# Four of twelve weight chunks rounded and clamped in steps 64 to 66 of attention instead of in the loop

## The chip, the core and the metric

The kernel runs on one core of a Trainium2 chip. The metric is the device time of one execution in microseconds (us). Five engines work side by side, each on its own queue of instructions, and wait for one another on semaphores: TensorE (PE in the profile, its weight loads PEld), VectorE (DVE), ScalarE (ACT), GpSimd (POOL) and SyncE (SP), which issues DMAs.

## The reference

A block of cross-attention and a feed-forward with quantised weights, on x of 16 x 128 x 256 and a context of 16 x 128 x 128, in float32:

```
x = x + attention(layernorm(x), ctx, Wq, Wk, Wv, Wo, gq, gk)     # 16 heads of 128, q and k normed
x = x + ffn(layernorm(x), w_gate, w_up, w_down, ln_weight)

weight_quant(w):     s = 1 / clip(mean(|w|), 1e-5);   clip(round(w * s), -1, 1) / s
activation_quant(x): s = 127 / clip(max(|x|), 1e-5);  clip(round(x * s), -128, 127) / s
ffn: h = silu(q(x) @ q(w_gate)) * (q(x) @ q(w_up));  h = rms_norm(h) * ln_weight;  q(h) @ q(w_down)
```

The hidden width of the feed-forward is 1024. Each of the three weights is reduced to -1, 0 and 1 times one scale.

## The kernel before

Attention is cut into 64 steps, one for each of 16 batches and 4 groups of 4 heads. A step is a pipeline: in step s, TensorE makes q and k of group s, the sums and scores of groups 1 and 3 steps back, the output of the group 6 steps back and its projection 7 steps back; the other engines do the stages between. So attention reaches to step 71. `steps` (L332) writes every engine's queue by hand: steps 0 to 3 (`fill`) and 4 to 7 (`early`) straight, then a loop of 12 passes with four steps each (`step`, steps 8 to 55), then `drain` straight from step 56. From step 65 on, each `drain` step is followed by a step of the feed-forward (`ffn`), whose own loop runs after.

A step's work by engine, with the lines that the profile shows:
- TensorE: `q_product` (24 matmuls KQ<-hT,wqs; it waits for `qlo_ok` of the step before), sums of squares (L1388), k product, scores (SO<-kT,qhl), output (SO<-pT,cs), projection `e_product` (EB<-As,wvo).
- ScalarE: four exponentials with their sums (L721), three copies of q (L743, L745, L638), four squares of k (L761), the copy `o_high` (L776).
- VectorE: `p_sums` (L1016), `row_max` (L1058), `p_reciprocal` (L1042), `q_low` (L1076, which signals `qlo_ok`), `k_norm` (L1085), `biases` (L1094), `p_high` (L1155, a cast), `o_low` (L1161) and more.
- GpSimd: `q_square_low` (L530), `p_scaled` (L543), `kq_roots` (L553, a power on eight elements a partition), `p_low` (L565).

The feed-forward's weights lie in `stage` as 6144 floats a partition: gate in the first third, up in the second, down in the last. They are made ternary in 12 chunks of 512 columns, one in each pass of the loop. ScalarE rounds a chunk in place by adding a large constant (`ffn_round`, L709, ahead of the exponentials of the pass's first step, signal `wr_ok`). VectorE takes the constant off and clamps from below into a half-precision tile `tern`, which lies in `raw` (`ffn_clamp`, L1141, first step, signal `wcl_ok`), and clamps from above one step later (`ffn_ternary`, L1135, signal `wc_ok`). The feed-forward waits for all 12 before its first matmul (`AT_GU`, its step 2) and on GpSimd in its step 3, which overwrites `stage`.

Of the kernel before, what the change touches and what calls it, by code (L numbers as in the profile page):

```python
# [8 lines left out]
ACT = mybir.ActivationFunctionType  # L9
# [11 lines left out]
NT = B * G  # L21
# [28 lines left out]
FFN_AT = NT + AT_X - AT_GU - 1  # L50
F_CHUNKS = 12
FW = 3 * KT * FF // F_CHUNKS
PREP_AT = NT - 2
ROOTS_ON, CENTER_ON = 1, 2
LN_FIRST = (PREP_AT - AT_E - 1) // G
# [15 lines left out]
def build_program(nc, xP, ctxP, ctxT, wqP, wk, wvP, woP, gqkP, wgP, wuP, wdP, lnw, out):  # L71
    stack = ExitStack()
    with stack:
# [258 lines left out]
        def straight(step, lo, hi):  # L332
            for s in range(lo, hi):
                step(s // G, s % G)

        def steps(eng, fill, early, step, drain, ffn):

            straight(fill, 0, G)
            straight(early, G, 2 * G)
            with eng.Fori(2, 2 + F_CHUNKS) as b:  # L340
                for g in range(G):
                    step(b, g)
            straight(drain, G * (2 + F_CHUNKS), FFN_AT)
            for s in range(2 * G):
                if FFN_AT + s < NT + AT_E + 1:
                    drain((FFN_AT + s) // G, (FFN_AT + s) % G)
                ffn(s // G, s % G)
            with eng.Fori(2, B // G) as b:
                for g in range(G):
                    ffn(b, g)  # L350
            straight(ffn, B, B + AT_FO)
# [5 lines left out]
        def now(b, g):  # L357

            return G * b + g if isinstance(b, int) else -1
# [123 lines left out]
        def _(pool):  # L483
# [113 lines left out]
            def ffn(b, g):  # L597
                if now(b, g) == 0:
                    pool.wait_ge(wm_ok, 1)
                if now(b, g) == 3:  # L600
                    pool.wait_ge(lnr_in, 16)
                    pool.wait_ge(wc_ok, F_CHUNKS)
                if live(b, g, 3, B):
                    s, r = (g - 3) % 2, (g - 3) % SLOTS
                    need(pool, f_hh, b, g, 3)
# [20 lines left out]
                if now(b, g) == G + 2:  # L626
                    ffn_roots(1)

            steps(pool, fill, early, step, drain, ffn)


        @block.scalar
        def _(act):
# [71 lines left out]
            def ffn_round(b, g):  # L705
                if not isinstance(b, int) and g == 0:
                    c = bass.ds((b - 2) * FW, FW)
                    act.wait_ge(wscl_ok, 1)
                    act.activation(stage[:, c], stage[:, c], ACT.Copy,  # L709
                                   scale=winv[:, bass.ds(b - 2, 1)], bias=ROUND).then_inc(wr_ok, 1)  # L710

            def exponentials(b, g):
                if live(b, g, AT_X):
# [89 lines left out]

            def step(b, g):
                ffn_round(b, g)
                exponentials(b, g)
                q_pieces(b, g)
                k_squares(b, g)
                o_high(b, g)

            def drain(b, g):
                exponentials(b, g)
                q_pieces(b, g)
                k_squares(b, g)
                o_high(b, g)

            def ffn(b, g):
# [22 lines left out]
                if live(b, g, 3, B):  # L840
                    s, r = (g - 3) % 2, (g - 3) % SLOTS
                    need(act, f_hh, b, g, 3)
                    need(act, f_va2, b, g, 3, 4)
                    act.activation(hjunk[:, s, :], hh[:, s, :], ACT.Square, scale=FF ** -0.5,
                                   accum_out=hss[:, r, :]).then_inc(f_sq, 1)
                if live(b, g, AT_GU, B):
                    r = (g - AT_GU) % SLOTS
                    s = (g - AT_GU) % 2
                    if now(b, g) == AT_GU + 1:
                        act.wait_ge(plo_ok, NT)  # L850
                    need(act, f_g, b, g, AT_GU)
                    need(act, f_hh, b, g, AT_GU, 2)
                    need(act, f_cg, b, g, AT_GU)
                    act.activation(sil[s], KQ[:, :], ACT.Silu, scale=xcg[:, r, 0:1]).then_inc(f_sil, 1)
                if live(b, g, AT_T, B):
                    s = (g - AT_T) % 2
# [4 lines left out]
                if now(b, g) == 2 * G - 1:  # L861
                    act.wait_ge(f_nm, 2)

            steps(act, fill, early, step, drain, ffn)


        @block.vector
        def _(dve):
# [268 lines left out]
            def ffn_clamp(b, g):  # L1137
                if not isinstance(b, int) and g == 0:
                    c = bass.ds((b - 2) * FW, FW)
                    dve.wait_ge(wr_ok, b - 1)  # L1140
                    dve.tensor_scalar(tern[:, c], stage[:, c], -ROUND, -1.0, ALU.add, ALU.max).then_inc(wcl_ok, 1)  # L1141

            def residual(b, g):
                if (g - AT_E) % G == G - 1 and live(b, g, AT_E):
                    bb = batch(b, g, AT_E)
                    need(dve, e_ps, b, g, AT_E)
                    dve.scalar_tensor_tensor(out=xs[:, bb, :], in0=EB[:, 0:DM], scalar=osc[:, 0:1],
                                             in1=xs[:, bb, :], op0=ALU.mult, op1=ALU.add).then_inc(x1_ok, 1)
# [55 lines left out]
            def step(b, g):  # L1204
# [13 lines left out]
                p_high(b, g)  # L1218
                o_low(b, g)

            def drain(b, g):
                k_high(b, g)
                q_norm(b, g)
# [6 lines left out]
                x1_stats(b, g)  # L1230
                variances_first(b, g)
                k_low(b, g)
                p_high(b, g)
                residual(b, g)
                o_low(b, g)
# [63 lines left out]
                    dve.scalar_tensor_tensor(out=hh[:, s, :], in0=TM[:, :], scalar=xcg[:, r, 1:2], in1=sil[s],  # L1299
                                             op0=ALU.mult, op1=ALU.mult).then_inc(f_hh, 1)  # L1300

            steps(dve, fill, early, step, drain, ffn)


        @block.tensor
        def _(te):
# [204 lines left out]
            def ffn(b, g):  # L1511
# [4 lines left out]
                    for s in (exp_ok, olo_ok):  # L1516
                        te.wait_ge(s, NT)
                if now(b, g) == AT_GU:
                    te.wait_ge(wc_ok, F_CHUNKS)
                    for s in (klo_ok, qlo_ok, qse_ok, nb_ok, pss_ok, kse_ok):  # L1520
                        te.wait_ge(s, NT)
                if now(b, g) == AT_DN:
                    te.wait_ge(x1_ok, B)
                if live(b, g, AT_GU, B):
                    s = (g - AT_GU) % 2
# [28 lines left out]
                                        start=j == 0, stop=j == FJ - 1)  # L1554
                    ins.then_inc(f_y, 1)

            steps(te, fill, early, step, drain, ffn)


_OUT = (B, SQ, DM)  # L1560
# [31 lines left out]
```

## Time and profile before

| | us |
|---|---|
| median of 3 runs | 460.64 (459.96 to 461.10) |
| the profiled execution | 461.22 |
| its span, first to last instruction | 459.4 |
| busy in the span: DVE, ACT, PE, POOL | 423.5, 421.8, 399.0, 386.8 |

How the span divides: the set-up with steps 0 to 7 to about 82 us, the loop to 319, the rest of attention to about 384, the feed-forward to the end, with an overlap of the last two from about 366. The numbers of the profile are one execution's; "idle before" of a row is the time in which the engine stood ahead of it, with what ended that.

### The profile page before, as it was taken

How to read it: one execution, taken by the hardware profiler on the slowest of the kernel's cores; microseconds unless marked ns; L12 is line 12 of the kernel's file. 1: busy time of each engine (PE TensorE's matmuls, PEld its weight loads, DVE VectorE, ACT ScalarE, POOL GpSimd, SP SyncE). 2: the span in 40 equal slices, each digit the busy share in tenths (PEclk: the TensorE clock that was granted, in tenths of full speed). 3: DMA queues.
4: the chain of work that ended last, by engine and by line, in shares of the span. 5: the costliest groups of instructions: out<-in, count | busy, mean ns of one | idle time of the engine just before them, and what ended most of it. 6: DMA issues, size and time to landing. Idle time of an engine off the chain costs nothing.

```text
span 459.4 us, 14672 instructions
## 1 busy us (share of the span) xinstructions
PE 399.0 (87%) x4462; PEld 311.7 (68%) x4462; DVE 423.5 (92%) x1245; ACT 421.8 (92%) x1460; POOL 386.8 (84%) x360
## 2 busy tenths in 40 slices
PE   0447976899999999999999999999999679788885
PEld 0336755588788878878788787888887546555553
DVE  3889999799999999999999999999999868999995
ACT  3688999899999999999999999999999589899972
POOL 2127676699999999999999999999999967888882
PEclk9998999899999999999999999999999999999999
DMA  8941853347445444444544544554666531000011
GB/s 291 429 193 25 294 96 71 70 94 160 100 105 115 110 98 112 112 107 101 113 109 97 114 113 93 115 114 92 116 107 103 116 70 24 11 25 34 23 36 58
DMA packets 140238, 50.18 MB, mean 109 GB/s; under 512 B 135856, under 2 KB 137904, under 8 KB 139312
## 3 DMA queue, kind: packets, MB, share of 16 engines
q1 hardware_dynamic: 139920, 48.78, 42.8%
q10 hardware_dynamic: 288, 1.05, 0.6%
q8 instruction: 13, 0.21, 0.2%
q14 instruction: 17, 0.14, 0.1%
HBM read 14.16 MB, written 2.10 MB: 35 GB/s over the span
## 4 chain that ended last, share of the span: by engine, by line
PE 53%; DVE 17%; POOL 13%; issue 11%; ACT 3%; DMA 2%; POOLq 0%; DVEq 0%; SPq 0%; ACTq 0%
PE KQ L386 17%; PE EB L386 14%; PE SO L386 14%; PE TK L386 4%; POOL rkq L553 3%; POOL phl L565 2%; POOL stage L607 2%; DVE ham L1242 2%; POOL work L543 2%; DMA stage<-in_wqP 2%; PE TM L1388 2%; POOL qshl L530 2%; POOL hrr L613 1%; DVE work L897 1%; DVE wqs L956 1%
## 5 line engine op out<-in xcount | busy, mean ns | idle before, releaser
L553 POOL TENSOR_TENSOR rkq<-kqe,negh 128x8 f32<-128x8 f32 x65 | 107.0, 1646 | 13.4 <-DVE kqe L1085 13.2
L721 ACT ACTIVATE work<-SO,nbias,rkq 128x128 f32<-128x128 f32 x256 | 111.7, 527 | 0.8 <-DVE kqe L1085 0.6
L386 PE MATMUL KQ<-hT,wqs 128*128 (+1 forms) x1536 | 101.9, 224 | 11.6 <-DVE qhl L1076 8.4
L386 PEld LDWEIGHTS KQ<-hT,wqs 128*128 128x128 f16 x1536 | 93.9, 100 | 18.4 <-issue 13.8
L386 PE MATMUL EB<-As,wvo 128*128 128x256 f16 x768 | 95.4, 274 | 0.2 <-issue 0.2
L530 POOL TENSOR_TENSOR qshl<-work,qshl 128x512 f16<-128x512 f32 x64 | 74.5, 1165 | 19.9 <-ACT work L745 19.9
L386 PEld LDWEIGHTS EB<-As,wvo 128*128 128x128 f16 x768 | 75.6, 99 | 23.0 <-issue 0.8
L565 POOL TENSOR_TENSOR phl<-work,phl 128x512 f16<-128x512 f32 x64 | 74.1, 1158 | 5.6 <-DVE phl L1155 5.4
L543 POOL TENSOR_TENSOR work<-work,rinv 128x512 f32<-128x512 f32 x64 | 66.6, 1040 | 4.1 <-DVE rinv L1042 4.1
L721 ACT ACTIVATION_READ_ACCUMULATOR work<-SO,nbias,rkq 128x1 f32 x256 | 62.1, 245 | 0.0
L386 PEld LDWEIGHTS SO<-kT,qhl 128*128 128x128 f16 x768 | 47.2, 97 | 18.3 <-issue 12.0
L386 PE MATMUL SO<-kT,qhl 128*128 128x128 f16 x768 | 53.3, 219 | 6.0 <-ACT work L721 6.0
L386 PE MATMUL SO<-pT,cs 128*128 128x512 f16 x192 | 52.5, 383 | 4.8 <-DVE wvo L1161 3.6
L776 ACT ACTIVATE wvo<-SO 128x512 f16<-128x512 f32 x64 | 49.1, 767 | 6.1 <-PE SO L386 6.0
L638 ACT ACTIVATE qhl<-KQ,gcol 128x512 f16<-128x512 f32 x64 | 50.9, 795 | 0.0
L743 ACT ACTIVATE qshl<-KQ 128x512 f16<-128x512 f32 x64 | 46.0, 719 | 2.6 <-PE KQ L386 2.5
L607 POOL TENSOR_TENSOR stage<-work,raw 128x1024 f32<-128x1024 f32 x16 | 37.9, 2368 | 11.1 <-DVE work L1299 11.1
L1076 DVE SCALAR_TENSOR_TENSOR qhl<-KQ,gcol,qhl 128x512 f16<-128x512 f32 x64 | 47.2, 738 | 0.0
L745 ACT ACTIVATE work<-KQ 128x512 f32<-128x512 f32 x64 | 44.1, 690 | 0.0
L1161 DVE SCALAR_TENSOR_TENSOR wvo<-SO,wvo 128x512 f16<-128x512 f32 x64 | 43.7, 683 | 0.0
L1058 DVE TENSOR_REDUCE TM<-SO 128x4 f32<-128x512 f32 x59 | 40.1, 680 | 1.3 <-PE SO L386 0.8
L761 ACT ACTIVATE kjunk<-KQ 128x128 f16<-128x128 f32 x128 | 37.7, 449 | 0.0
(158 smaller groups left out, 908.9 us busy)
## 6 DMA issues: line engine op xcount, KB each, us to landing
xs<-in_xP SPq DMA_DIRECT2D x4, 512.0 KB, 21.2
stage<-in_wqP SPq DMA_DIRECT2D x4, 512.0 KB, 10.8
wvo<-in_woP SPq DMA_DIRECT2D x1, 2048.0 KB, 18.1
out<-wqs SPq DMA_DIRECT2D x16, 128.0 KB, 1.7
raw<-in_ctxT ACTq DMA_DIRECT2D x1, 1024.0 KB, 6.5
wvo<-in_wvP SPq DMA_DIRECT2D x1, 1024.0 KB, 13.7
raw<-in_ctxP SPq DMA_DIRECT2D x1, 1024.0 KB, 20.0
kT<-khl SPq DMA_TRANSPOSE x64, 2.7
```

The lines of the kernel that those rows point to most:

```text
L386: last = matmul(out, lhsT=left(i), rhs=right(j), start=start and n == 0, stop=stop and n == 2)
L530: pool.tensor_tensor(qshl[:, s, 1, :], qsq[:, s, :], qshl[:, s, 0, :], ALU.subtract).then_inc(qslo_ok, 1)
L543: pool.tensor_tensor(heads(pn[:, s, :]), heads(pe[:, s, :]), spread(rinv[:, s, :], SKV), ALU.mult).then_inc(pn_ok, 1)
L553: pool.tensor_tensor(rkq[:, g % 4, :], kqe[:, g % 2, :], negh[:, 0:2 * HG], ALU.pow).then_inc(root_ok, 1)
L565: pool.tensor_tensor(phl[:, s, 1, :], pn[:, s, :], phl[:, s, 0, :], ALU.subtract).then_inc(plo_ok, 1)
L607: pool.tensor_tensor(hw[:, s, :], hh[:, s, :], lnr, ALU.mult).then_inc(f_hw, 1)
L638: return act.activation(o, i, ACT.Copy, scale=s)
L721: ins = act.activation(pe[:, s, c], SB[:, c], ACT.Exp, scale=rkq[:, (g - AT_X + 1) % 4, HG + h:HG + h + 1], bias=nbias[:, s, h:h + 1], acc ...
L743: act.activation(qshl[:, s, 0, :], QB, ACT.Square, scale=SQ_SHIFT)
L745: act.activation(qsq[:, s, :], QB, ACT.Square, scale=SQ_SHIFT).then_inc(qsq_ok, 1)
L776: act.activation(ohl[:, s, 0, :], OB, ACT.Copy, scale=O_SHIFT).then_inc(ohi_ok, 1)
L1076: dve.scalar_tensor_tensor(out=qhl[:, g, 1, :], in0=QB, scalar=gcol[:, 0:1], in1=qhl[:, g, 0, :], op0=ALU.mult, op1=ALU.subtract).then_inc ...
```

## The change

The loop is split in two: eight passes (`GU_CHUNKS`) with a chunk each, which cover gate and up, and four passes of the same four steps without one. ScalarE and VectorE get a function `plain` for the second loop; TensorE and GpSimd use the same `step` in both. The four chunks of the down weights are rounded on ScalarE in `drain` steps 64 and 65, two in each, and clamped on both sides on VectorE in steps 65 and 66. TensorE's wait for `wc_ok` is cut to eight chunks ahead of the gate and up products and a wait for twelve stands ahead of the down product (`AT_DN`). GpSimd's wait for the chunks goes by `wcl_ok`, and ScalarE has two waits for `wcl_ok` ahead of the first writes that may touch the last third of `stage`.

```diff
+GU_CHUNKS = 2 * F_CHUNKS // 3
+LATE_ROUND = {NT: (8, 10), NT + 1: (10, 12)}
+LATE_CLAMP = {NT + 1: (8, 10), NT + 2: (10, 12)}
...
-            with eng.Fori(2, 2 + F_CHUNKS) as b:
+            with eng.Fori(2, 2 + GU_CHUNKS) as b:
                 for g in range(G):
                     step(b, g)
+            with eng.Fori(2 + GU_CHUNKS, 2 + F_CHUNKS) as b:
+                for g in range(G):
+                    plain(b, g)
...
-                    pool.wait_ge(wc_ok, F_CHUNKS)
+                    pool.wait_ge(wcl_ok, F_CHUNKS)
...
+            def rounded(i):
+
+                act.activation(stage[:, i * FW:(i + 1) * FW], stage[:, i * FW:(i + 1) * FW], ACT.Copy,
+                               scale=winv[:, i:i + 1], bias=ROUND).then_inc(wr_ok, 1)
+
+            def late_rounds(b, g):
+                for i in range(*LATE_ROUND.get(now(b, g), (0, 0))):
+                    rounded(i)
...
             def drain(b, g):
                 exponentials(b, g)
+                late_rounds(b, g)
                 q_pieces(b, g)
...
+                    if now(b, g) == 3:
+                        act.wait_ge(wcl_ok, F_CHUNKS)
...
+                    if now(b, g) == AT_GU:
+                        act.wait_ge(wcl_ok, F_CHUNKS)
...
+            def late_clamps(b, g):
+                for i in range(*LATE_CLAMP.get(now(b, g), (0, 0))):
+                    c = slice(i * FW, (i + 1) * FW)
+                    dve.wait_ge(wr_ok, i + 1)
+                    dve.tensor_scalar(tern[:, c], stage[:, c], -ROUND, -1.0, ALU.add, ALU.max).then_inc(wcl_ok, 1)
+                for i in range(*LATE_CLAMP.get(now(b, g), (0, 0))):
+                    c = slice(i * FW, (i + 1) * FW)
+                    dve.wait_ge(wcl_ok, i + 1)
+                    dve.tensor_scalar(tern[:, c], tern[:, c], 1.0, None, ALU.min).then_inc(wc_ok, 1)
...
                 k_low(b, g)
+                late_clamps(b, g)
                 p_high(b, g)
...
                 if now(b, g) == AT_GU:
-                    te.wait_ge(wc_ok, F_CHUNKS)
+                    te.wait_ge(wc_ok, GU_CHUNKS)
...
                 if now(b, g) == AT_DN:
+                    te.wait_ge(wc_ok, F_CHUNKS)
                     te.wait_ge(x1_ok, B)
```

On ScalarE, steps 64 to 66 (the exponentials of a step, L721 before and L736 now, open each) read before:

```order
L721 ACTIVATE work,TM<-SO,nbias,rkq 128x128 x4
L776 ACTIVATE wvo<-SO 128x512
L721 ACTIVATE work,TM<-SO,nbias,rkq 128x128 x4
L776 ACTIVATE wvo<-SO 128x512
L830 ACTIVATE wqs<-xs,fnm,fvar 128x256
L721 ACTIVATE work,TM<-SO,nbias,rkq 128x128 x4
```

and now:

```order
L736 ACTIVATE work,TM<-SO,nbias,rkq 128x128 x4
L720 ACTIVATE stage<-stage,winv 128x512 x2
L791 ACTIVATE wvo<-SO 128x512
L736 ACTIVATE work,TM<-SO,nbias,rkq 128x128 x4
L720 ACTIVATE stage<-stage,winv 128x512 x2
L791 ACTIVATE wvo<-SO 128x512
L849 ACTIVATE wqs<-xs,fnm,fvar 128x256
L736 ACTIVATE work,TM<-SO,nbias,rkq 128x128 x4
```

Two rounds of a chunk stand between the exponentials and `o_high` in each of the steps 64 and 65.

On VectorE, step 65 from its `p_sums` to the cast `p_high` of step 66, before (the rows on xam, xcl and xsc are the feed-forward's first step):

```order
L1016 TENSOR_SCALAR pss<-TM 128x4
L1058 TENSOR_REDUCE TM<-SO 128x4
L1042 RECIPROCAL rinv<-pss 128x4
L1094 SCALAR_TENSOR_TENSOR nbias<-TM,rkq 128x4
L1155 CAST phl<-work 128x512
L1161 SCALAR_TENSOR_TENSOR wvo<-SO,wvo 128x512
L1262 TENSOR_REDUCE xam<-wqs 128x1
L1270 TENSOR_SCALAR xcl<-xam 128x1
L1284 RECIPROCAL xsc<-xcl 128x1
```

and now, from the same place on, with the first rows of step 66's clamps after the rows left as they were:

```order
L1117 SCALAR_TENSOR_TENSOR nbias<-TM,rkq 128x4
L1170 TENSOR_SCALAR raw<-stage 128x512 x2
L1174 TENSOR_SCALAR raw<-raw 128x512 x2
L1188 CAST phl<-work 128x512
L1194 SCALAR_TENSOR_TENSOR wvo<-SO,wvo 128x512
L1311 TENSOR_REDUCE xam<-wqs 128x1
L1319 TENSOR_SCALAR xcl<-xam 128x1
L1333 RECIPROCAL xsc<-xcl 128x1
L1039 TENSOR_SCALAR pss<-TM 128x4
L1081 TENSOR_REDUCE TM<-SO 128x4
L1065 RECIPROCAL rinv<-pss 128x4
L1117 SCALAR_TENSOR_TENSOR nbias<-TM,rkq 128x4
```

Two clamps and two minima stand between `biases` (nbias) and `p_high` (phl) in step 65, and the same four again behind the last row shown, in step 66.

## Rows read from the trace of the kernel before

**Rows 1.** One loop pass: us, busy PE, PEld, DVE, ACT, POOL; clock, DMA, GB/s
```profile
259.90:279.60 19.70, 19.70 (x252) 16.01 (x250) 19.30 (x61) 19.70 (x83) 19.50 (x18) 1.00 0.47 107
```

**Rows 2.** Timeline of PE, two heads of steps: start us, us, instructions merged
```profile
278.65 1.48 PE L386 MATMUL EB<-As,wvo 128*128 128x256 f16 x12
280.10 1.67 PE L386 MATMUL KQ<-hT,wqs 128*128 x24
...
283.77 1.47 PE L386 MATMUL EB<-As,wvo 128*128 128x256 f16 x12
285.08 1.50 PE L386 MATMUL KQ<-hT,wqs 128*128 x24
```

**Rows 3.** Line L386 from 280.0 to 281.9: register operations of PE's sequencer
```profile
L386 PEldq FUSED_REGOPS  x4: 46/46/46, 280.0 to 280.4; - x4
```

**Rows 4.** Timeline of DVE around the head of a pass with a chunk
```profile
279.22 0.74 DVE L1076 SCALAR_TENSOR_TENSOR qhl<-KQ,gcol,qhl 128x512 f16<-128x512 f32 x1
...
286.14 0.42 DVE L1141 TENSOR_SCALAR raw<-stage  x1
286.47 0.42 DVE L1155 CAST phl<-work 128x512 f16<-128x512 f32 x1
...
290.89 0.28 DVE L1135 TENSOR_SCALAR raw<-raw  x1
```

**Rows 5.** Waits in the loop, 101.7 to 319: us in total, times, longest
```profile
PEld KQ L386 <- issue: 2.6, 11, 0.3
POOL qshl L530 <- ACT work L745: 2.4, 11, 0.4
```

**Rows 6.** Timeline of POOL in the same pass
```profile
285.51 1.63 POOL L553 TENSOR_TENSOR rkq<-kqe,negh 128x8 f32<-128x8 f32 x1
```

**Rows 7.** Timeline of ACT in the same pass: the round of a chunk
```profile
279.75 0.86 ACT L709 ACTIVATE stage<-stage,winv  x1
```

**Rows 8.** Timeline of ACT, `o_high` of steps 64 and 65 [idle before <-releaser]
```profile
362.11 0.60 ACT L776 ACTIVATE wvo<-SO 128x512 f16<-128x512 f32 x1 [1.66 <-PE SO L386]
...
367.04 0.60 ACT L776 ACTIVATE wvo<-SO 128x512 f16<-128x512 f32 x1 [2.68 <-PE SO L386]
```

**Rows 9.** Timeline of DVE, steps 65 and 66
```profile
368.73 0.43 DVE L1155 CAST phl<-work 128x512 f16<-128x512 f32 x1 [1.73 <-POOL work L543]
...
370.77 0.70 DVE L1058 TENSOR_REDUCE TM<-SO 128x4 f32<-128x512 f32 x1 [0.23 <-PE SO L386]
...
372.70 0.43 DVE L1155 CAST phl<-work 128x512 f16<-128x512 f32 x1 [1.03 <-POOL work L543]
```

**Rows 10.** Timeline of POOL, steps 64 to 66
```profile
366.54 1.15 POOL L565 TENSOR_TENSOR phl<-work,phl 128x512 f16<-128x512 f32 x1
367.65 1.04 POOL L543 TENSOR_TENSOR work<-work,rinv 128x512 f32<-128x512 f32 x1
...
371.63 1.04 POOL L543 TENSOR_TENSOR work<-work,rinv 128x512 f32<-128x512 f32 x1 [1.02 <-DVE rinv L1042]
```

**Rows 11.** Timeline of DVE at 82 us: `k_norm`, from SBUF to SBUF
```profile
82.23 1.02 DVE L1085 TENSOR_SCALAR kqe<-kss,epsk 128x4 f32<-128x4 f32 x1 [0.18 <-ACT kjunk L761]
```

**Rows 12.** Timeline of POOL at the same time
```profile
82.06 1.16 POOL L565 TENSOR_TENSOR phl<-work,phl 128x512 f16<-128x512 f32 x1 [1.62 <-DVE phl L1155]
```

**Rows 13.** Group of `k_norm` over the whole execution: busy us, mean ns
```profile
L1085 DVE TENSOR_SCALAR kqe<-TM,epsk 128x4 f32<-128x4 f32 x56 | 12.2, 218 | 1.8 <-ACT kjunk L761 1.5
```

**Rows 14.** Timeline of PE: the output product of step 67
```profile
374.26 0.81 PE L386 MATMUL SO<-pT,cs 128*128 128x512 f16 x3 [1.30 <-DVE wvo L1161]
```

**Rows 15.** Columns as in rows 1, 82 to 89.4 us
```profile
82.00:86.00 4.00, 2.22 (x37) 1.63 (x35) 2.34 (x6) 3.38 (x13) 2.80 (x2) 1.00 0.29 66
86.00:89.40 3.40, 3.40 (x17) 1.90 (x15) 3.27 (x12) 3.40 (x17) 3.06 (x3) 0.50 0.02 5
```

**Rows 16.** Timeline of PE: the hole ahead of 86 us
```profile
85.32 0.85 PE L386 MATMUL SO<-kT,qhl 128*128 128x128 f16 x12 [1.78 <-ACT work L721]
```

More of the change, by code:

```diff
@@ L334, in straight, with steps @@
                 step(s // G, s % G)
-        def steps(eng, fill, early, step, drain, ffn):
+        def steps(eng, fill, early, step, plain, drain, ffn):
             straight(fill, 0, G)
             straight(early, G, 2 * G)
-            with eng.Fori(2, 2 + F_CHUNKS) as b:
+            with eng.Fori(2, 2 + GU_CHUNKS) as b:
                 for g in range(G):
                     step(b, g)
+            with eng.Fori(2 + GU_CHUNKS, 2 + F_CHUNKS) as b:
+                for g in range(G):
+                    plain(b, g)
             straight(drain, G * (2 + F_CHUNKS), FFN_AT)
@@ L627, in ffn @@
                     ffn_roots(1)
-            steps(pool, fill, early, step, drain, ffn)
+            steps(pool, fill, early, step, step, drain, ffn)
         @block.scalar
@@ L805, in step, with plain @@
                 ffn_round(b, g)
+                plain(b, g)
+            def plain(b, g):
                 exponentials(b, g)
@@ L862, in ffn @@
                     act.wait_ge(f_nm, 2)
-            steps(act, fill, early, step, drain, ffn)
+            steps(act, fill, early, step, plain, drain, ffn)
         @block.vector
@@ L1219, in step, with plain @@
                 o_low(b, g)
+            def plain(b, g):
+                x1_stats(b, g)
+                p_sums(b, g)
+                q_norm(b, g)
+                k_high(b, g)
+                p_reciprocal(b, g)
+                row_max(b, g)
+                q_low(b, g)
+                k_norm(b, g)
+                biases(b, g)
+                k_low(b, g)
+                residual(b, g)
+                p_high(b, g)
+                o_low(b, g)
             def drain(b, g):
@@ L1300, in ffn @@
                                              op0=ALU.mult, op1=ALU.mult).then_inc(f_hh, 1)
-            steps(dve, fill, early, step, drain, ffn)
+            steps(dve, fill, early, step, plain, drain, ffn)
         @block.tensor
@@ L1555, in ffn @@
                     ins.then_inc(f_y, 1)
-            steps(te, fill, early, step, drain, ffn)
+            steps(te, fill, early, step, step, drain, ffn)
 _OUT = (B, SQ, DM)
```

## Prediction

> **What bounds the kernel now.** I read the stages first: busy time by stretch shows one pass of the attention loop (four steps, 19.56 us) with TensorE and ScalarE busy all the time, VectorE and GpSimd 98% and 99% [rows 1]. Such a balance says nothing of what a freed engine is worth; that is in the pass itself. TensorE's timeline there reads as bursts without a hole, but the burst that opens a pass differs from the others. The twelve EB matmuls ahead of it start at 278.65 and it starts at 280.10, 1.45 us later; in the next step the same two rows are 1.31 us apart. It then takes 1.67 us where the burst of the next step takes 1.50 [rows 2]. So the head of a pass costs 0.14 + 0.17 = 0.31 us. Its cause stands in two rows. The four register operations that set that burst's addresses run at 280.0 to 280.4, between the matmuls [rows 3]; and `q_product` waits for `qlo_ok`, which VectorE's L1076 gives at 279.22 + 0.74 = 279.96 [rows 4], just before. TensorE's queue stood at this wait, so the register operations could not run ahead of the array. Over eleven passes the waits sum to 2.6 us for the weight loads of these bursts, and to 2.4 us for GpSimd's L530 on ScalarE's L745, 0.24 and 0.22 us a pass [rows 5].
>
> VectorE and ScalarE are late at the head because of what a pass carries beside attention: the round L709 on ScalarE (0.86 us [rows 7]) ahead of the exponentials, the clamp L1141 (0.42 us, 0.33 to the next start) and the minimum L1135 (0.28 us) on VectorE [rows 4]. In the steps after attention's products have ended (from step 64, about 358 us) another thing bounds: a chain that goes back and forth between VectorE and GpSimd, in which each engine has holes.
>
> **What the change takes out.** Passes 9 to 12 lose a round, a clamp and a minimum each: 0.86 us on ScalarE and 0.42 + 0.28 = 0.70 us on VectorE. TensorE's own work stays, so a pass can gain no more than its head, 0.31 us. VectorE has to be about 0.3 us earlier at L1076 for that, and 0.70 less work (0.33 + 0.20 of it in starts) is enough. The head of pass 9 still stands behind pass 8, which has a chunk; the heads of passes 10, 11 and 12 gain: 3 x 0.31 = 0.93 us if TensorE sets the pace, 3 x 0.22 = 0.66 if GpSimd's wait does. I take 0.8 us. Bounds: 4 x 0.31 = 1.24 above, 0 below if the head stays as it is. The second loop has a setup of its own; the rows of the existing heads bound it by 0 and 0.31 us, and I take 0, since it stands at the head of pass 9 that I give no gain.
>
> **What the change puts in.** ScalarE gets two rounds in step 64 and two in step 65, 2 x 0.86 = 1.72 us each, behind the exponentials. The copy `o_high` behind them stood idle 1.66 us in step 64 and 2.68 us in step 65 before its matmul ended [rows 8]. Cost at most 0.06 us; I take 0, and if that cover were gone the price would be 1.72 a step. VectorE gets two clamps and two minima in steps 65 and 66, between `biases` (L1094) and `p_high` (L1155): 2 x 0.33 + 2 x 0.20 = 1.06 us in starts (the minimum's 0.28 less 0.08 of overlap), 1.40 by whole durations. Behind them in the queue wait `p_high` and, through it, GpSimd's `p_low`; `o_low` and, through it, the next output matmul. `p_high` stood idle for GpSimd's L543, 1.73 us in step 65 and 1.03 us in step 66 [rows 9]. By this cover alone step 65 costs nothing and step 66 between 1.06 - 1.03 = 0.03 and 1.40 - 1.03 = 0.37 us.
>
> The cover has a fault: while VectorE is idle here, GpSimd is streaming. Its L565 runs 366.54 to 367.69, L543 367.65 to 368.69, and in step 66 L543 371.63 to 372.67 [rows 10], just where the clamps would run. In the loop this never happens: clamp and `p_high` run at 286.14 to 286.89 [rows 4], inside GpSimd's L553 (285.51 to 287.14, eight elements a partition [rows 6]), and keep their usual times. Where a small operation of VectorE between two SBUF tiles met GpSimd's 512-element L565, it did not: L1085 took 1.02 us and ended at 83.25, GpSimd's L565 at 83.22 [rows 11, 12]. The 56 of its group in the loop and the drain take 0.22 us in the mean [rows 13]. So it stood until about 0.19 us before GpSimd's end. The clamps are that kind of operation (512 elements in 0.33 us), so I let them and GpSimd's L565 and L543 go one after the other.
>
> Here a rule weighs in. The Trainium skill, page "SBUF — State Buffer", section "Who interferes with whom", says that VectorE's two-port modes (tensor_scalar and casts among them) and GpSimd share a pair of ports, held for the whole instruction by whichever starts first. By the rule alone the cast inside L553 would have been held up too, which rows 4 and 6 do not show; the collision in rows 11 and 12 is as the rule has it. With the rule the sum is the one that follows, without it the first rival's.
>
> Step 65: the hole ahead of `p_high` opens at 368.73 - 1.73 = 367.00, and starts lie some 0.08 before the end of the instruction ahead, so the clamps may start at 366.92 but get in when L565 lets go, at about 367.51. From there 1.06 us of VectorE and 1.05 - 0.19 = 0.86 us of L543 share one way: 367.51 + 1.92 = 369.43, where `p_high` stood at 368.73: +0.70. Of this the hole of 0.23 us ahead of L1058 [rows 9] takes up a part, which leaves 0.47 at step 66. Step 66: the hole opens at 372.70 - 1.03 = 371.67, so the clamps start at 371.59 + 0.47 = 372.06, L543 at about the same time: 372.06 + 1.92 = 373.98 against 372.70: +1.28. Whichever goes first, some of the last part overlaps; I take 1.2 us. Bounds: 0.03 (no collision) and 1.5 (nothing taken up by the hole). It reaches the end: `o_low` behind `p_high` frees TensorE's output product, which waited 1.30 us for it [rows 14] and starts the run of matmuls of the feed-forward.
>
> The other edits have one answer: the waits on `wcl_ok` and `wc_ok` find their counts reached some us before, the feed-forward's first matmul needs eight chunks, which the loop has made, and no DMA moves.
>
> **Sum.** -0.8 + 1.2 = +0.4 us. The profiled execution took 461.22 us (span 459.4 and 1.8 around it), 0.58 above the median 460.64 of the runs. On its own time the sum is 461.6; on the median 461.0 us. About 0.3%, 1.4 us, is what a measurement here can tell from no change, so I forecast no change.
>
> **Rivals.**
> 1. The clamps run beside GpSimd at their usual speed. For: the cast in L553 does; the profile has no clamp beside a 512-element GpSimd operation. Against: rows 11 and 12. Then only 0.03 to 0.37 is paid: 460.64 - 0.8 + 0.1 = 459.9 us (459.4 to 460.2).
> 2. The change doesn't bring what it takes out: the heads stay late, because another input of L1076 or the register operations themselves set them. For: all four engines sit within 2% of full in the loop, so the next limit is near. Against: VectorE's slack of 0.53 us is larger than the 0.31 asked. Then the drain's price stands alone, 460.64 + 1.2 = 461.8 us, up to 462.1 with the second loop's setup.
> 3. Slower: TensorE's clock. The granted clock was 0.50 (1.2 GHz) at 86.0 to 89.4, after TensorE had been busy 2.22 of 4.00 us [rows 15], with one hole of 1.78 us in it [rows 16]. In the drain the output product of step 67 has waited 1.30 us; with the collision it waits 1.30 + 1.2 = 2.5 us, longer than that hole. If the clock falls there, 3.4 us at half speed lose 1.7 us, in the run of matmuls that opens the feed-forward: 461.0 + 1.7 = 462.7 us. Against: the clock stayed at full (2.4 GHz) across all holes of the drain so far. It decides only if both collisions come as priced, so that this hole grows by the whole 1.2 us.
>
> **Chances.** Forecast 0.50 at 461.0 (460.5 to 461.5); rival 1 0.20; rival 2 0.17; rival 3 0.13. The range leaves out rival 3 and little else: 459.5 to 462.2. Faster by over 0.3% (below 459.3): the low tail of rival 1, 0.05. Slower by over 0.3% (above 462.0): rival 3 and the upper end of rival 2, 0.18. Within: 0.77.
>
> **What would show it.** In the profile after: the burst that opens passes 11 and 12 1.31 us behind EB and 1.50 long, as in other steps, and GpSimd's wait for L745 gone there (else rival 2). ScalarE's `o_high` of steps 64 and 65 still waiting for TensorE. In steps 65 and 66 a clamp or GpSimd's L543 shown far over 0.42 and 1.04 us, and `p_high` about 0.7 and 1.2 us behind its place (else rival 1). Granted clock 1.00 from 90 us to the end (else rival 3). Wrong altogether I would be if the second loop stalls at its entry, or if the drain holds a slack further on that takes the delay up.

## The result, and the profile after

The changed kernel takes 462.77 us in the median of 20 runs (460.45 to 465.78); the kernel before, run on the same chip, 460.68 us (459.68 to 463.02). The ratio is 1.005, 95% interval 1.0033 to 1.0067: 2.1 us, 0.5%, slower. A ratio, here and below, is an estimate from the single runs of both kernels, not the quotient of the two medians; one run of the kernel before on a later chip, at 689.61 us with a granted clock of 0.577, is left out of it. Forecast was 461.0 us, no change, within 459.5 to 462.2: the median lies above the range, and the direction is the one that had 0.18.

The profiled execution of the changed kernel took 461.01 us (span 459.2), at the low end of its runs and even 0.2 us below the profiled execution before. That is no contradiction, and it is the first thing to clear up. The execution shown before had TensorE at 0.50 at 86.0 to 89.4 us [rows 15]; this one had not, and its first loop pass takes 21.57 us in place of 23.08, 1.5 us less, far ahead of anything that the change touches. So two profiles must be compared stage by stage, from a common mark. I take the start of the last q burst (step 63): everything ahead of it is fill and loop, everything behind it drain and feed-forward.

The heads of the plain passes, in TensorE's and VectorE's timeline of the changed kernel (start us, duration us, then the instruction; idle time and releaser in brackets):

```profile
277.21 1.47 PE L392 MATMUL EB<-As,wvo 128*128 128x256 f16 x12
278.56 1.69 PE L392 MATMUL KQ<-hT,wqs 128*128 x24
...
283.56 1.50 PE L392 MATMUL KQ<-hT,wqs 128*128 x24
```

```profile
267.20 0.70 DVE L1081 TENSOR_REDUCE TM<-SO 128x4 f32<-128x512 f32 x1 [0.29 <-PE SO L392]
...
272.01 0.70 DVE L1081 TENSOR_REDUCE TM<-SO 128x4 f32<-128x512 f32 x1 [0.36 <-PE SO L392]
...
274.51 0.47 DVE L1180 SCALAR_TENSOR_TENSOR xs<-EB,osc,xs 128x256 f32 x1
...
275.83 0.41 DVE L1032 BATCH_NORM_STATS2 st<-xs  x1
...
277.10 0.67 DVE L1081 TENSOR_REDUCE TM<-SO 128x4 f32<-128x512 f32 x1
277.68 0.74 DVE L1099 SCALAR_TENSOR_TENSOR qhl<-KQ,gcol,qhl 128x512 f16<-128x512 f32 x1
```

They answer to [rows 2, 4]. The burst starts 1.35 us behind EB (1.45 before, 1.31 in other steps) and still takes 1.69 us (1.67 before, 1.50 elsewhere). VectorE's L1099, on which it waits, ends 277.68 + 0.74 = 278.42, 1.21 us behind the start of EB, where before L1076 ended at 1.31. So the freed VectorE came 0.10 us earlier and no more. With less to do it now stands idle at the row maxima (L1081) of the two steps ahead, waiting for TensorE's scores, 0.29 and 0.36 us. At the head itself the row maximum does not wait. Between the last waiting row maximum and the head stand two operations that only the last step of a pass has: the residual L1180 (0.39 us to the next start) and the statistics L1032 (0.34).

The drain, in the timelines of VectorE, GpSimd, ScalarE and TensorE, answering to [rows 8 to 10, 14]:

```profile
365.35 2.18 DVE L1170 TENSOR_SCALAR raw<-stage 128x512 f16<-128x512 f32 x2
367.44 0.48 DVE L1174 TENSOR_SCALAR raw<-raw 128x512 f16<-128x512 f16 x2
367.85 0.41 DVE L1188 CAST phl<-work 128x512 f16<-128x512 f32 x1
...
370.38 1.60 DVE L1170 TENSOR_SCALAR raw<-stage 128x512 f16<-128x512 f32 x2
371.89 0.48 DVE L1174 TENSOR_SCALAR raw<-raw 128x512 f16<-128x512 f16 x2
372.30 0.41 DVE L1188 CAST phl<-work 128x512 f16<-128x512 f32 x1
```

```profile
364.90 1.16 POOL L571 TENSOR_TENSOR phl<-work,phl 128x512 f16<-128x512 f32 x1
366.02 1.22 POOL L549 TENSOR_TENSOR work<-work,rinv 128x512 f32<-128x512 f32 x1
...
370.42 1.27 POOL L549 TENSOR_TENSOR work<-work,rinv 128x512 f32<-128x512 f32 x1 [0.70 <-DVE rinv L1065]
```

```profile
361.28 0.60 ACT L791 ACTIVATE wvo<-SO 128x512 f16<-128x512 f32 x1 [1.25 <-PE SO L392]
...
365.40 0.60 ACT L791 ACTIVATE wvo<-SO 128x512 f16<-128x512 f32 x1 [0.66 <-PE SO L392]
```

```profile
369.65 1.47 PE L392 MATMUL EB<-As,wvo 128*128 128x256 f16 x12
370.99 0.41 PE L1589 MATMUL TK<-ident_f,wqs 128*128 128x128 f32 x2
373.85 0.81 PE L392 MATMUL SO<-pT,cs 128*128 128x512 f16 x3 [2.45 <-DVE wvo L1194]
```

A pair of clamps takes 2.18 and 1.60 us where the loop has 0.42 for one. The four of them alone, by the view of that line:

```profile
L1170 DVE TENSOR_SCALAR raw<-stage x4: 417/1128/1264, 365.3 to 370.7; 128x512 f16<-128x512 f32 x4
```

One (0.42 us) met nothing; the others lasted 1.00 to 1.26. GpSimd's product L549 took 1.22 and 1.27 us at the two places where it met a clamp; its other 62 executions in this trace stay within 1.06. In step 66 the order can be read off: a clamp at 370.38, then GpSimd's L549 to 370.42 + 1.27 = 371.69, then the second clamp, which ends 371.97. The two engines take turns. The holes of `p_high` [rows 9] are gone, and the output product of step 67 waits 2.45 us where it waited 1.30 [rows 14]. ScalarE's rounds cost nothing: `o_high` still waits for TensorE behind them.

From the starts of TensorE's bursts, for the profiled executions without fill ahead of the loop (us; step 40 to 56 is the distance from the head of pass 9 to the first step of the drain, four passes; the end is the start of the last instruction):

```
                             step 40     step 63 to     step 63
                             to 56       output of 67   to the end
before                       78.15       21.40          106.51
after                        77.88       22.62          107.93
after, second execution      77.95       22.61          107.92
after, third execution       77.88       22.62          109.36
loop split alone             77.80       21.39          107.37
drain's work alone           78.14       22.61          109.71
clamps in another form       77.96       23.69          109.03
clamps that read PSUM        77.88       21.87          107.17
after, step 67's hole filled 77.90       22.64          107.96
after, four holes filled     77.96       22.62          107.93
```

So the loop gives 0.19 to 0.35 us, and the drain takes 1.22 us in every execution of the changed kernel. Behind the output product of step 67 stands a remainder. It is 0.2 us in each of these kernels that has both halves of the change, and larger where TensorE's clock fell behind this place: in the third execution, in the drain's work alone, and in the loop split alone, which has its output product on time but the clock at 0.53 in the mean from 448.6 to 452.2 us.

### The profile page after: what moved, and what is told of

The parts are those of the page before. It is cut to its first block, busy times and chain, and to the rows that moved or that the text cites. A ratio compares the mean times of both kernels' runs of the same rounds, so it can differ in the third digit from the quotient of the medians.

```text
span 459.2 us, 14666 instructions
## 1 busy us (share of the span) xinstructions
PE 399.5 (87%) x4462; PEld 311.8 (68%) x4462; DVE 425.5 (93%) x1245; ACT 422.7 (92%) x1460; POOL 387.3 (84%) x360
## 4 chain that ended last, share of the span: by engine, by line
POOL 28%; PE 27%; DVE 18%; issue 17%; ACT 7%; DMA 2%; POOLq 1%; DVEq 0%; SPq 0%; ACTq 0%
POOL rkq L559 9%; PE KQ L392 8%; PE EB L392 7%; PE SO L392 7%; POOL phl L571 6%; POOL work L549 5%; POOL qshl L536 4%; POOL stage L613 2%; ACT work L736 2%; DVE ham L1291 2%; DMA stage<-in_wqP 2%; PE TK L392 2%; POOL hrr L619 1%; DVE work L1348 1%; DVE wqs L979 1%
## 5 line engine op out<-in xcount | busy, mean ns | idle before, releaser
L736 ACT ACTIVATE work<-SO,nbias,rkq 128x128 f32<-128x128 f32 x256 | 111.2, 516 | 2.0 <-DVE nbias L1117 1.4
L571 POOL TENSOR_TENSOR phl<-work,phl 128x512 f16<-128x512 f32 x64 | 74.2, 1160 | 7.0 <-DVE phl L1188 7.0
L549 POOL TENSOR_TENSOR work<-work,rinv 128x512 f32<-128x512 f32 x64 | 67.1, 1048 | 3.4 <-DVE rinv L1065 3.4
L736 ACT ACTIVATION_READ_ACCUMULATOR work<-SO,nbias,rkq 128x1 f32 x256 | 59.2, 234 | 0.0
L1099 DVE SCALAR_TENSOR_TENSOR qhl<-KQ,gcol,qhl 128x512 f16<-128x512 f32 x64 | 47.2, 738 | 0.0
L758 ACT ACTIVATE qshl<-KQ 128x512 f16<-128x512 f32 x64 | 44.9, 701 | 1.4 <-PE KQ L392 1.3
L1081 DVE TENSOR_REDUCE TM<-SO 128x4 f32<-128x512 f32 x59 | 40.4, 684 | 4.2 <-PE SO L392 3.7
```

Of the source, the lines that this page charges most:

```text
L549: pool.tensor_tensor(heads(pn[:, s, :]), heads(pe[:, s, :]), spread(rinv[:, s, :], SKV), ALU.mult).then_inc(pn_ok, 1)
L571: pool.tensor_tensor(phl[:, s, 1, :], pn[:, s, :], phl[:, s, 0, :], ALU.subtract).then_inc(plo_ok, 1)
L736: ins = act.activation(pe[:, s, c], SB[:, c], ACT.Exp, scale=rkq[:, (g - AT_X + 1) % 4, HG + h:HG + h + 1], bias=nbias[:, s, h:h + 1], acc ...
L758: act.activation(qshl[:, s, 0, :], QB, ACT.Square, scale=SQ_SHIFT)
L1099: dve.scalar_tensor_tensor(out=qhl[:, g, 1, :], in0=QB, scalar=gcol[:, 0:1], in1=qhl[:, g, 0, :], op0=ALU.mult, op1=ALU.subtract).then_inc ...
```

## The experiments

**Which half costs the time.** The yardstick is the changed kernel itself, once more and unedited:

> The changed kernel once more, as the yardstick of this chip and for the trace of a second execution. Theory A (two clamps of the drain go one after the other with GpSimd, +1.2 us in every execution, and on top of it TensorE's clock falls to 0.50 in the drain in part of the executions): +1.5 to +2.5 us on the kernel before in the median, at least +1.0 at the low end of the runs; the mean granted clock of the runs differs from run to run and the slower ones have the lower clock. Theory B (the second loop or the code behind it costs the time): the same median, but no relation to the granted clock. Theory C (no cost beyond the collision): +0.9 us.

Measured 463.24 us (460.88 to 466.13) against 460.79 before on the same chip, ratio 1.007 (1.0043 to 1.0097). Theory C falls: the median is 2.45 us above. The profiled execution was again the shortest of its six. That slower runs have the lower granted clock came true in part. Of all 35 runs of the changed kernel, the five with a mean clock of 0.992 took 460.4 to 461.0 us, and the 13 above 463.5 us all have 0.984 to 0.988; but ten with 0.962 to 0.970 lie between, at 462.0 to 463.4, so the mean clock alone does not give the time. The loop split alone, with no late work:

```diff
-LATE_ROUND = {NT: (8, 10), NT + 1: (10, 12)}
-LATE_CLAMP = {NT + 1: (8, 10), NT + 2: (10, 12)}
+LATE_ROUND = {}
+LATE_CLAMP = {}
```

> The loop split alone: eight passes with a chunk, four without, and nothing in the drain. The last four chunks are neither rounded nor clamped (their columns hold a constant instead, written by one transfer in step 12), so a third of the weights of the feed-forward is missing from the result. Theory A: -0.2 to -0.4 us on the kernel before, the plain passes 0.09 us shorter each as in the trace of the changed kernel, and the spread of the kernel before. Theory B: +1 to +2 us, as the changed kernel. My prediction's working would have -0.8.

Measured 460.59 us (459.61 to 463.43), ratio 1.0002 (0.9983 to 1.0021). The four plain passes gained 0.35 us in its trace. The kernel leaves the last four chunks out. The second loop costs nothing that shows, and theory B falls. The other half: the kernel before with its twelve-pass loop, and the drain's work a second time.

```diff
             def drain(b, g):
                 exponentials(b, g)
+                late_rounds(b, g)
...
                 k_low(b, g)
+                late_clamps(b, g)
                 p_high(b, g)
```

The rounds go to a scratch tile; the clamps and minima rewrite chunks 8 to 11 with the values that they have.

> The kernel before with its loop of twelve passes, and the four rounds (to a scratch tile), clamps and minima of chunks 8 to 11 done a second time in steps 64 to 66 where the change puts them. Theory A: +1.2 us from the collision, and with the clock's falls +2 to +2.5 us in the median; p_high of steps 65 and 66 0.7 and 1.2 us later against the same step 64. Theory B: within 0.3 us of the kernel before.

Measured 463.63 us (461.10 to 466.26), ratio 1.006 (1.0035 to 1.0085): 2.8 us, all of the loss (2.45 on this chip); that it is more fits what the loop no longer gives, but lies within the spread. Its trace has 22.61 us to the output product, as the changed kernel, and it caught what rival 3 had described (TensorE's timeline, and busy time by stretch with the granted clock in the third column from the end):

```profile
377.08 1.06 PE L389 MATMUL SO<-pT,cs 128*128 128x512 f16 x3 [2.44 <-DVE wvo L1185]
377.93 2.77 PE L389 MATMUL EB<-As,wvo 128*128 128x256 f16 x12
380.49 1.24 PE L1532 MATMUL KQ<-raw,wqs 128*128 128x512 f16 x4
```

```profile
373.00:377.40 4.40, 1.96 (x17) 1.41 (x15) 4.37 (x12) 3.50 (x12) 2.43 (x2) 1.00 0.28 63
377.40:380.90 3.50, 3.50 (x16) 2.13 (x14) 2.45 (x10) 2.70 (x4) 2.54 (x4) 0.51 0.33 75
```

Behind the hole of 2.44 us the clock is at 0.50 for 3.4 us; the twelve EB matmuls take 2.77 us in place of 1.47, and the feed-forward's second gate product starts 30.14 us behind step 63's burst, where it is 28.48 in the changed kernel's first two executions: 1.66 us for the fall.

**What the clamps collide with.** First another form of the same clamp, with a column of -1 as a second tensor:

```diff
-dve.tensor_scalar(tern[:, c], stage[:, c], -ROUND, -1.0, ALU.add, ALU.max).then_inc(wcl_ok, 1)
+dve.scalar_tensor_tensor(out=tern[:, c], in0=stage[:, c], scalar=-ROUND,
+                         in1=negone[:, :].to_broadcast([P, FW]),
+                         op0=ALU.add, op1=ALU.max).then_inc(wcl_ok, 1)
```

> The changed kernel with that other form of the four clamps and nothing else. Theory A: the hole ahead of the output product of step 67 shrinks from 2.45 to 1.3 to 1.8 us; the collision's 1.22 us goes but for 0.5 at most, and the falls of the clock behind that hole with it: median 460.3 to 461.2 us, the kernel before within 0.5 us. If any VectorE operation between two SBUF tiles collides: +2 us on the kernel before, as the changed kernel.

Measured 464.85 us (461.83 to 467.31), ratio 1.0096 (1.0058 to 1.0134). My expectation was wrong: this form collides too, and for longer. VectorE and GpSimd in its drain:

```profile
365.07 2.78 DVE L1172 SCALAR_TENSOR_TENSOR raw<-stage,negone 128x512 f16<-128x512 f32 x2
...
370.70 2.13 DVE L1172 SCALAR_TENSOR_TENSOR raw<-stage,negone 128x512 f16<-128x512 f32 x2
```

```profile
365.81 1.50 POOL L551 TENSOR_TENSOR work<-work,rinv 128x512 f32<-128x512 f32 x1
...
370.74 1.54 POOL L551 TENSOR_TENSOR work<-work,rinv 128x512 f32<-128x512 f32 x1 [0.70 <-DVE rinv L1067]
```

GpSimd's product, 1.04 us alone, takes 1.50, and the output product of step 67 is 2.29 us late instead of 1.22: the turns are longer because the instructions are (the one clamp that met nothing took 0.68 us, where the first form's took 0.42). A third kernel went back to the first form and took SBUF away from the reading side. The rounds write to PSUM banks that are free after step 63 (that of chunk 11 moves to step 66, as it takes a bank that chunk 8 has used):

```diff
-LATE_ROUND = {NT: (8, 10), NT + 1: (10, 12)}
+LATE_ROUND = {NT: (8, 10), NT + 1: (10, 11), NT + 2: (11, 12)}
...
+        LATE_BANK = {8: KQ[:, 0:GW], 9: QB, 10: TKf, 11: KQ[:, 0:GW]}
-act.activation(stage[:, i * FW:(i + 1) * FW], stage[:, i * FW:(i + 1) * FW], ACT.Copy,
+act.activation(LATE_BANK[i], stage[:, i * FW:(i + 1) * FW], ACT.Copy,
...
-dve.tensor_scalar(tern[:, c], stage[:, c], -ROUND, -1.0, ALU.add, ALU.max).then_inc(wcl_ok, 1)
+dve.tensor_scalar(tern[:, c], LATE_BANK[i], -ROUND, -1.0, ALU.add, ALU.max).then_inc(wcl_ok, 1)
```

> The changed kernel with the four late rounds written into PSUM banks that are free by then instead of back into their SBUF columns (chunk 11's in step 66), so that the clamps read PSUM and write SBUF; the minima stay between two SBUF tiles. Theory A, in the form that VectorE is held up where it reads SBUF at two streams' width while GpSimd streams: the clamps take 0.55 to 0.65 us each beside GpSimd and GpSimd's product keeps 1.04; only the minima wait. p_high of step 65 +0.2 and of step 66 +0.5 us in all (0.76 and 1.22 to 1.24 in the changed kernel); the output product of step 67 0.5 us behind its place instead of 1.2. If a clamp that writes SBUF collides whatever it reads: 1.2 us or more as before, with clamps of over 1 us.

```profile
365.16 1.28 DVE L1176 TENSOR_SCALAR raw<-KQ 128x512 f16<-128x512 f32 x2
366.36 0.94 DVE L1180 TENSOR_SCALAR raw<-raw 128x512 f16<-128x512 f16 x2
...
369.83 0.68 DVE L1176 TENSOR_SCALAR raw<-TK 128x512 f16<-128x512 f32 x1
370.43 0.68 DVE L1176 TENSOR_SCALAR raw<-KQ 128x512 f16<-128x512 f32 x1
```

```profile
365.91 1.04 POOL L550 TENSOR_TENSOR work<-work,rinv 128x512 f32<-128x512 f32 x1
...
369.87 1.04 POOL L550 TENSOR_TENSOR work<-work,rinv 128x512 f32<-128x512 f32 x1 [0.79 <-DVE rinv L1071]
```

```profile
372.98 0.81 PE L393 MATMUL SO<-pT,cs 128*128 128x512 f16 x3 [1.76 <-DVE wvo L1200]
```

Each clamp now takes 0.68 us, slower than 0.42 alone, but beside GpSimd, whose product is back at 1.04. Only the minima, which still go from SBUF to SBUF, waited once (0.94 for two, 0.48 elsewhere). The output product is 0.47 us late, where 0.5 was expected. Measured 461.13 us (459.88 to 462.10) against 460.09, ratio 1.0013 (0.9993 to 1.0033). The collision is shown for these operations: a clamp of VectorE that reads and writes SBUF, in either form, and GpSimd's 512-element operations go one after the other; read from PSUM, the same clamp does not. It does not hold for everything that VectorE reads from SBUF and writes there. In the drain of the changed kernel the feed-forward's reduction L1311 runs wholly inside GpSimd's L571, and neither is held up: all 16 executions of L1311 run beside a GpSimd operation of 512 or 1024 elements and take 0.40 to 0.41 us, and L571 takes its usual 1.16:

```profile
368.79 0.40 DVE L1311 TENSOR_REDUCE xam<-wqs 128x1 f32<-128x256 f32 x1
```

```profile
368.34 1.16 POOL L571 TENSOR_TENSOR phl<-work,phl 128x512 f16<-128x512 f32 x1 [1.10 <-DVE phl L1188]
```

**TensorE's clock.** Idle products in the holes keep TensorE busy without changing what it computes. In the drain of the changed kernel:

```diff
+FILL_AT = {(NT, 's'): 5, (NT + 1, 's'): 3, (NT + 2, 's'): 6, (NT + 3, 'o'): 9}
...
+                    for _ in range(n):
+                        te.matmul(KQ[:, 0:GW], lhsT=cTs[:, 0, 0:SKV], rhs=wks[:, 0, 0:GW], start=True, stop=True)
```

> The changed kernel with 23 idle products on TensorE in the holes of the drain (5, 3 and 6 ahead of the scores of steps 64, 65 and 66, 9 ahead of the output product of step 67; 128x512, into a PSUM bank that nothing uses there; about 0.21 us each at full clock, less than the hole each stands in). Theory A: the clock stays at full from 350 us on in every execution, so the slower runs go: median +0.7 to +1.2 us on the kernel before, and less spread. If the clock of the drain has nothing to do with it: the changed kernel's median, +2 us, or more where the idle products come in the way.

Measured 462.47 us (460.62 to 464.19) against 463.24 for the changed kernel on that chip: 0.8 us less, as the theory's direction has it, though the intervals of the two ratios overlap (1.0016 to 1.0061 and 1.0043 to 1.0097), and still 1.7 above the kernel before, more than the 0.7 to 1.2 expected. Its profiled execution had the clock down at 39.0 to 45.8 and 86.8 to 90.2 us, ahead of the loop's second pass, and nowhere in the drain. So there are falls that have nothing to do with the change, and the next kernels filled the holes ahead of the loop as well.

```diff
+FILL_AT = {(1, 'q'): 14, (2, 'a'): 14, (7, 'f'): 9, (8, 's'): 13,
...
             straight(early, G, 2 * G)
+            straight(step, 2 * G, 3 * G)
```

> The kernel before with idle products on TensorE (128x256 into PSUM banks that nothing reads there, about 0.11 us each) in its holes ahead of the loop (14 and 14 in steps 1 and 2, 9 in step 7, 13 in step 8), and 10, 6 + 5, 11 and 8 in steps 64 to 67; the first pass of the loop is written out so that step 8 can have its own. Theory A: the spread of the kernel before (459.5, about 461.3 and about 463 us) comes from stretches at 0.50 that fall at 43 or at 86 us in part of the executions and cost 2.2 and 1.7 us each; without them all runs lie within 0.7 us of the low end: median 459.3 to 460.0, that is -0.8 to -1.5 us on the kernel before. If the spread has another cause, the same three levels remain.

> The changed kernel with the same idle products ahead of the loop, and 10, 6, 11 and 18 in steps 64 to 67. Theory A: the clock's part of the change is gone and the collision's stays: +1.0 to +1.3 us on the same kernel without the change (1.22 in the drain, 0.2 behind it, -0.3 in the loop), and as little spread; about 460.6 us. If the excess of the changed kernel over its own trace (2.1 us in the median where the trace has 1.1) is not TensorE's clock: +2 us here too.

> The last kernel with the four clamps of the drain written in another form, scalar_tensor_tensor with a column of -1 as second tensor (10 idle products instead of 18 ahead of the output product of step 67). Theory A with the form as cause: the clamps take 0.55 to 0.65 us each beside GpSimd's 1.04 and nothing is held up; step 65 costs nothing, step 66 0.5 us at most: 0.7 to 1.2 us below the last kernel, about 459.6 us. If any VectorE operation between two SBUF tiles collides: p_high as late as there or later, and the time the same or up to 0.5 us more.

The kernel before so filled: 461.02 us (460.70 to 462.15); the changed one: 461.23 (460.49 to 462.61); the other form of clamp: 463.10 (462.22 to 463.34); the kernel before without fill, on that chip, 460.30 (459.28 to 463.45). The spread shrinks from 4.2 to 1.5 us, which speaks for the clock as the source of the levels of the kernel before. Its runs do not show it by their mean clock: those at 0.993 lie anywhere from 459.3 to 463.2 us. The totals missed: the idle products ahead of step 2's products began in a stretch at 0.50 (39.2 to 42.6 us; TensorE of the filled kernel before; at 0.11 us each they would take 1.5 us), and the work behind them starts at 43.85 us, where it started at 43.15 before, with the q burst ahead of both at 38.69:

```profile
42.07 1.95 PE L1474 MATMUL SO<-wks,ident 128*128 128x256 f16 x14
43.85 1.03 PE L1312 MATMUL SO<-wvo 128*128 128x256 f32 x4
```

The pair of totals therefore does not price the change (0.2 us where the drain of the two traces differs by 22.62 - 21.46 = 1.16; the filled kernel before reaches step 8 1.1 us later in its trace, at 81.85 us against 80.73). Fill in steps 7 and 8 alone did better:

```diff
+FILL_AT = {(7, 'f'): 9, (8, 's'): 13}
```

The last of the three that follow has the drain's fill as well.

> The kernel before with 9 and 13 idle products on TensorE in the holes of steps 7 and 8 alone, the first pass of the loop written out. Theory A: the stretch at 0.50 that falls at 86 us in part of the executions (1.65 us there) is gone, the one at 43 us (2.2 us) stays: most runs at 459.3 to 460.2 us, a few at 461.5 to 462.5; median 0.3 to 0.9 us below the kernel before. If the idle products cost more than they save: above it.

> The changed kernel with the same two edits. Theory A: the drain's 1.22 us and 0.2 behind it less 0.3 in the loop on the same kernel without the change, and in part of the executions 1.5 us more where the clock falls behind the hole of step 67: low end +1.1, median +1.1 to +2.0 us on it. If the change adds to the falls ahead of the loop and not to those of the drain: the low end as far off, but no levels 1.5 us above the others.

> The last kernel with idle products in the drain too (10, 6 and 11 ahead of the scores of steps 64 to 66, 18 of 0.11 us ahead of the output product of step 67). Theory A: the low end stays at +1.1 us on the kernel without the change and the upper levels of the last kernel go: median +1.0 to +1.3. If they stay, the falls behind the hole are not what sets them.

460.51 us (459.27 to 461.89) for the kernel before, 462.05 (460.29 to 463.15) for the changed one, 461.26 (460.60 to 462.75) with the drain filled too. The change costs 1.02 us at the low end and 1.54 in the median; filling the drain takes 0.8 of the median away and adds 0.3 at the low end, with overlapping intervals again (1.0009 to 1.0048 without, 1.0006 to 1.0039 with). The gain expected of the fill itself (0.3 to 0.9 below the kernel before, 460.09 on that chip) did not come. Last, only the hole that grew:

```diff
+FILL_AT = {(NT + 3, 'o'): 9}
```

> The changed kernel with nine idle products on TensorE (128x512, 0.21 us each at full clock) ahead of the output product of step 67, where it waits 2.45 us, and nowhere else. If the falls behind this hole make the rest: low end as the changed kernel's (460.5 to 461.0), median 0.6 to 1.2 us below it on the same chip, no run above 464.5. If the falls lie elsewhere in the drain or ahead of the loop: the same median within 0.4 us, and runs above 465.5 as before.

> The changed kernel, unchanged, beside the last run. +1.5 to +2.5 us on the kernel before in the median. If the profiled execution is one of the longer ones, its trace should show a stretch at 0.50 that begins at 375 to 379 us, behind the hole of step 67, and the feed-forward's first products about 1.5 us later against the scores of step 63 than in the first trace.

The changed kernel 463.15 us (462.00 to 465.93), ratio 1.0067 (1.0037 to 1.0097); with nine idle products in this one hole 461.68 (460.58 to 464.03), ratio 1.0015 (0.9990 to 1.0039). That is 1.5 us in the medians for one hole, with intervals that barely meet; the first fill, which has the same nine products there and more elsewhere, took 0.8. The TensorE of the kernel with nine:

```profile
372.07 2.10 PE L1553 MATMUL KQ<-wks,cTs 128*128 128x512 f16 x9
374.68 0.81 PE L393 MATMUL SO<-pT,cs 128*128 128x512 f16 x3 [0.51 <-DVE wvo L1195]
```

and in the third execution of the unchanged kernel, whose loop and drain run within about 0.2 us of the second's up to this place (timeline; then busy time by stretch):

```profile
373.64 1.44 PE L392 MATMUL SO<-pT,cs 128*128 128x512 f16 x3 [2.44 <-DVE wvo L1194]
374.88 2.37 PE L392 MATMUL EB<-As,wvo 128*128 128x256 f16 x12
377.08 1.03 PE L1556 MATMUL KQ<-raw,wqs 128*128 128x512 f16 x4
```

```profile
370.40:373.30 2.90, 0.80 (x7) 0.42 (x5) 2.90 (x7) 2.76 (x11) 1.80 (x2) 1.00 0.40 90
373.30:376.70 3.40, 3.06 (x12) 1.77 (x13) 2.46 (x10) 1.56 (x4) 2.21 (x4) 0.50 0.34 77
```

The stretch at 0.50 begins at 373.3 us (375 to 379 was expected) and the feed-forward's second gate product starts 29.96 us behind step 63's burst, 1.49 us later than in the second execution (28.47). Of 35 runs of the changed kernel 7 lie above 465.5 us; of the 24 runs of the two kernels that add fill to its drain alone none lies above 464.2. How often the fall comes is not settled run by run, as only the profiled execution of each kernel has a trace.

## Why the prediction was wrong

**The gain in the loop, -0.8 us: the first failed step.** "VectorE's slack of 0.53 us is larger than the 0.31 asked." The heads of three passes gained 0.09 us each, not 0.31, and step 56 a few hundredths: 0.19 to 0.35 us in all. That the burst waits for VectorE's L1099 was right. That VectorE is late there because of the chunk was not, or only for 0.1 us: the slack does not reach the head. One step ahead of it the row maximum waits for scores of TensorE itself, and the time freed on VectorE turned into a wait of 0.36 us there (0.29 a step earlier). What comes behind this wait, the residual and the statistics with 0.39 + 0.34 us of starts, has the head late with or without a chunk. This is read from the order of the rows; no run moved these two. The 0.17 us inside the burst stayed whole. That pass 9 gains nothing was right, and so was the price of 0 for the second loop's entry. This is rival 2, "the next limit is near", and it alone puts the sum at 460.64 - 0.25 + 1.2 = 461.6, still inside the range.

**The price in the drain, +1.2 us: right in place, cause and size.** Forecast were +0.70 at step 65's `p_high` and 1.2 at step 66's; from the shared start of step 64's `p_high` the trace gives (367.85 - 363.38) - (368.73 - 365.02) = 0.76 and (372.30 - 363.38) - (372.70 - 365.02) = 1.24, and the output product of step 67 waits 2.45 us where 2.5 was said. Rival 1 is out. ScalarE's rounds are covered, as said.

**The clock: the second failed step.** Rival 3 gave the mechanism in full, a hole of 2.5 us ahead of step 67's output product and then a fall, at 1.7 us. Two traces show it, at 1.49 and 1.66 us, and filling the hole lowers the median by 1.5 us on one chip, so it probably comes in a good part of the executions; that it makes up the rest of the 2.1 us is argued, not counted run by run. I gave it 0.13 on the argument that "the clock stayed at full (2.4 GHz) across all holes of the drain so far". That was one execution of a kernel whose executions differ, and of a shorter hole. The same profile showed that such falls happen, at 86 us.

**What stays open.** From step 67 to the end the changed kernel loses another 0.2 us (107.93 - 106.51 = 1.42 where the drain's part is 1.22). It comes in at one place, in all three executions; VectorE's timeline of the first:

```profile
386.32 0.15 DVE L1333 RECIPROCAL xsc<-xcl 128x1 f32<-128x1 f32 x1
386.65 0.75 DVE L1338 TENSOR_SCALAR stage<-stage,hfa 128x1024 f32<-128x1024 f32 x1 [0.18 <-DVE hfa L1327]
```

Before, the second of the two started 0.12 us behind the first, here 0.33. It is 0.33 in every kernel with both halves of the change and its loop left as it is, whatever the form of the clamp or the fill of the drain, and 0.12 in the loop split alone, in the drain's work alone and in all kernels whose first pass is written out. So it goes with the kernel and not with the execution; what sets it is not known, and no run was made for it.

So the account is: -0.25 in the loop, +1.22 by turns between VectorE and GpSimd, +0.2 in the feed-forward, 1.2 us in an execution without a fall behind the hole, and 2.7 with one. The median of 2.1 lies between. The least costly form of the change is the one that reads PSUM; no kernel here that computes the whole result beats the kernel before.

The Trainium skill, page "SBUF — State Buffer", section "Who interferes with whom", also says that a VectorE instruction with two SBUF inputs contends with a GpSimd instruction that reads SBUF, and that one with at most one such input, outside the two-port modes, does not. The other form of clamp agrees with the first half (two inputs, GpSimd's product at 1.50 instead of 1.04), the clamps that read PSUM with the second (1.04 beside two clamps of 0.68).

## What to carry to other kernels

A hole of one engine is cover only for work that can run beside what the other engine does in that hole; look up what streams there, what kind of operation it is, and where the operands lie. Work taken off one engine of a balanced loop helps the others only as far as the first wait that stands in its queue ahead of what they wait for. And where a wait on the path of TensorE grows, price the clock behind it with a real chance, from more than one execution, before calling the result no change.

## What was not expected of the hardware

The executions of one kernel differ in where TensorE's clock falls. At the same places of the program, with the same work ahead of them, a stretch at 0.50 was there in one execution and not in another: 86 us in the profile before and not after; 373.3 in the third execution and not in the second. What it costs hangs on the place: 1.5 us at 86 us, 1.5 behind step 67's hole, nothing that shows at step 67 when it came at 359.2 to 362.6, ahead of TensorE's other holes. The kernel before is not free of it in the drain either: filled in steps 7 and 8 alone it had one at 365.3 to 368.8 us in its profiled execution, and its output product came 22.02 us behind step 63 in place of 21.40. Nor does the hole's length alone decide: the other form of clamp left one of 2.98 us ahead of step 67's output product, and its profiled execution had no fall behind it. And idle products can make things worse: 14 of them took 1.95 us where they met a stretch at half clock.
